# 24 products whose result nobody reads, in the last two full steps of an attention stage

## The chip, the cores and the metric

The kernel runs on one core of one Trainium2 chip. The metric is the device time of one execution in microseconds (us): from three runs of a kernel the median is taken. One further execution was taken by the profiler, and all durations below are from that one. TensorE has two clocks, 1.2 and 2.4 GHz; the profile gives the granted one as a share, 0.50 or 1.00, averaged over a stretch.

## The reference

The input x has 8 sequences of 256 tokens with 512 features. Three blocks follow each other, each adding to x: a mixture-of-experts layer, an attention layer, the mixture-of-experts layer again.

```python
x = x + 0.5 * ffn(layernorm(x), gate_w, expert_w)     # 8 experts 512 -> 512, top 2 of 8, softmax of the two
x = x + attn(layernorm(x), Wqk, bqk, Wv, bv, Wo, bo)  # 8 heads of 8 features, softmax over 256 keys
x = x + 0.5 * ffn(layernorm(x), gate_w, expert_w)
```

In the attention `scores = q @ k.T`, `attn = softmax(scores) / 8`, `out = attn @ v`, and `out @ Wo.T + bo` is added to x.

## The kernel before

**Three stages.** The first mixture layer normalises the tokens, routes each to two experts, gathers the rows by expert into 39 tiles of 128 (an indirect DMA each), multiplies each tile with its expert's weights, and scatters the result. The attention follows, then the second mixture layer with the same code. Each engine has its own program, written out by hand; engines meet only at semaphores. There is no planner.

**The attention** is a pipeline over the 8 sequences. `step(j)` runs for j from -2 to 8. In step j TensorE does four sequences' work at once, each for the part that exists: the *front* of sequence j + 2 (transposes of the normalised tokens, L1055, and the projections to q, k and v, L1288), the first scores of sequence j + 1, from which VectorE takes the row maxima (L1200, L895), the *core* of sequence j (scores again, with the maximum taken off, L1200; the exponential on ScalarE, L541; the product with v, `weighted`, L1221), and the *tail* of sequence j - 1 (transposes L1273 and L1294, the output projection L1235, the second layer's gate L1208). With 8 sequences the front ends with step 5 and the first scores with step 6, so that step 7 has core and tail alone, and step 8 the tail alone.

**Within a step** a loop over the 8 heads h sets TensorE's order by hand. Head h: core scores of h, first scores by the table `SCORED`, `weighted(h - 1)`, and then, at fixed heads, a piece of front or tail. `weighted(h - 1)` needs the exponential of head h - 1. The shapes differ: the scores use 32 rows of the array (32x128 weights), `weighted` uses 32 of its columns (128x32 weights); transposes and projections use 65 to 128 rows and 64 to 128 columns.

**The second layer's routing** is done meanwhile, a quarter at a time, on VectorE with small products on TensorE: `prefix(q)` (L1128 to L1132) counts tokens, VectorE's `place_...` pieces make the slots, `inverse(q)` (L1141) turns the slots into a list of rows. Quarter 2 falls into steps 7 and 8, quarter 3 behind step 8. Then `end()` writes the row numbers, GpSimd fetches the first rows by indirect DMA, and the second mixture layer begins.

**Unread products.** `fill(n, o)` (L1058 to L1061) issues n products of a 128x128 and a 128x512 piece of the weights into a bank that nobody reads. The kernel before has them in steps -2 and -1, in step 8 and around `prefix(3)` and `inverse(3)`, all on bank 7 in the attention. Nothing waits for them by a semaphore; but TensorE takes its instructions in order, and what stands behind waits until they are streamed.

Of the kernel before, what the change touches and what calls it, by code (L numbers as in the profile page):

```python
# [62 lines left out]
def build(nc, x, wqk, bqk, wv, bv, wo, bo, gate_w, expert_w, out):  # L63
# [5 lines left out]
    with ExitStack() as ctx:  # L69
# [6 lines left out]
        bank = [ctx.enter_context(nc.psum_tensor(f"bank{n}", [P, D], F32)) for n in range(8)]  # L76
# [137 lines left out]
        def has(lo, ahead):  # L214
            return 0 <= lo + ahead < BATCH
# [822 lines left out]
        def _(pe):  # L1038
# [14 lines left out]
            def turn_row(o, src):  # L1053
                for c in range(DC):
                    mm = nc.tensor.transpose(o[:, c * P:(c + 1) * P], src[:, c * P:(c + 1) * P], ident[:])  # L1055
                return mm

            def fill(n, o):  # L1058

                for _ in range(n):  # L1060
                    nc.tensor.matmul(o[:], w_hi[:, 0:P], w_hi[:, 0:D], start=True, stop=True)  # L1061
# [127 lines left out]
            def turn_heads(o, src):  # L1189

                src = src.rearrange("p b (s h) c -> p b s (h c)", s=SETS).bitcast(F32)
                for s in range(SETS):
                    for b in range(B):
                        mm = nc.tensor.transpose(o[:, (s * B + b) * P:(s * B + b + 1) * P], src[:, b, s, :], ident[:])  # L1194
                return mm

            def scores(o, stationary, moving, h):
                r, s = KR * (h % HS), h // HS
                for b in range(B):
                    mm = nc.tensor.matmul(o[:, b * SEQ:(b + 1) * SEQ], stationary[r:r + KR, s, b * P:(b + 1) * P],  # L1200
                                          moving[r:r + KR, s, :], start=True, stop=True)
                return mm

            def of_attention(t):

                for b in range(B):
                    at = GATE_AT + b * E
                    mm = nc.tensor.matmul(bank[OF_GATE[t]][:, at:at + E], ot[:, b, :], gate_o[:], start=True, stop=True)  # L1208
                mm.then_inc(A["m_out"], 1)

            def step(j):
                lo, odd = j, j % 2
                front, scored, core, tail = (has(lo, n) for n in (2, 1, 0, -1))
                f, s, t = j + 2, j + 1, j - 1

                def weighted(h):

                    pe.wait_ge(A["exp"], H * j + h + 1)
                    r, at = KR * (h % HS), (h // HS) * SEQ
                    for kb in range(B):  # L1220
                        mm = nc.tensor.matmul(bank[2][r:r + KR, at:at + SEQ], vaug[odd][:, kb, h, :],  # L1221
                                              probs[h % 2][:, kb * SEQ:(kb + 1) * SEQ], start=(kb == 0), stop=(kb == B - 1))
                    mm.then_inc(A["pv"], 1)

                for h in range(H):
                    if h == 1 and lo in RAMP:
                        fill(RAMP[lo][0], bank[7])
                    if tail and h == 5:
                        pe.wait_ge(A["o_sb"], t + 1)
                        if front:  # L1230
                            pe.wait_ge(A["base"], B * f + 1)
                        if lo == BATCH:
                            of_attention(t)
                        for b in (1, 0):
                            nc.tensor.matmul(bank[(3, 0)[b]][:], ot[:, b, :], wo_b[:], start=True, stop=True).then_inc(A["proj"], 1)  # L1235
                    if core:

                        if h == 0:
                            pe.wait_ge(A["q2_sb"], j + 1)
                        if h >= 2:  # L1240
                            pe.wait_ge(A["exp"], H * j + h - 1)
                        scores(bank[6 + h % 2], kt[odd], qt[odd], h).then_inc(A["st"], 1)
                    for g in SCORED[h] if scored else ():

                        if g == 0:
                            pe.wait_ge(A["kq_sb"], 2 * s + 2)
                        if g >= 2:
                            pe.wait_ge(A["max"], H * s + g - 1)
                        elif lo + 1 > 0:
                            pe.wait_ge(A["max"], H * s + g - 1)  # L1250
                            pe.wait_ge(A["q2_sb"], s)
                        scores(bank[4 + g % 2], qt[1 - odd], kt[1 - odd], g).then_inc(A["s"], 1)
                    if core and h >= 1:

                        if h == 1:
                            pe.wait_ge(A["v"], j + 1)
                            if lo > 0:
                                pe.wait_ge(A["ot_sb"], j)
                        weighted(h - 1)
                    if tail and h == 1:  # L1260

                        pe.wait_ge(A["ot_sb"], t + 1)
                        if lo > 1:
                            pe.wait_ge(A["x2"], B * t)
                            pe.wait_ge(A["logit"], t)
                        if lo in (4, 6):
                            pe.wait_ge(R[1]["took"], j - 2)
                        if lo in (5, 7):
                            pe.wait_ge(R[1]["sum"], (j - 3) // 2)
                        for b in range(B):  # L1270
                            for n in range(SETS):
                                at = (b * SETS + n) * P
                                mm = nc.tensor.transpose(bank[3][:, at:at + P], o_t[:, n, b, :], ident[:])  # L1273
                        mm.then_inc(A["o_nat"], 1)
                        if lo == BATCH:
                            inverse(2)
                            fill(2, bank[7])
                    if front and h in (1, 2):
                        b = h - 1
                        pe.wait_ge(A["xn"], B * f + b + 1)  # L1280
                        if lo > -2:
                            pe.wait_ge(A["kq_sb"], 2 * f)
                        turn_row(bank[b], xn2[b]).then_inc(A["tr"], 1)
                    if front and h in (3, 4):
                        b = h - 3
                        pe.wait_ge(A["xt"], B * f + b + 1)
                        for c in range(DC):
                            mm = nc.tensor.matmul(bank[b][:, 0:QK], xn2t[b][:, c * P:(c + 1) * P], wqkv[:, c, :],  # L1288
                                                  start=(c == 0), stop=(c == DC - 1))
                        mm.then_inc(A["qkv"], 1)  # L1290
                    if tail and h == 3:
                        pe.wait_ge(A["o"], t + 1)
                        for b in range(B):
                            mm = nc.tensor.transpose(bank[3][0:HD, b * P:(b + 1) * P], o_s[:, b, :], ident[:])  # L1294
                        mm.then_inc(A["o_tr"], 1)
                        if lo == BATCH:
                            fill(2, bank[7])
                    if lo == 7 and h == 4:
                        prefix(2)
                    if scored and h == 7:  # L1300
                        if lo == -1:
                            fill(4, bank[7])
                        pe.wait_ge(A["m_lo"], s + 1)
                        turn_heads(bank[5], q_exp[1 - odd]).then_inc(A["q2_tr"], 1)
                if lo in RAMP:
                    fill(RAMP[lo][1], bank[7])
                if front:
                    pe.wait_ge(A["qk_lo"], 3 * f + 3)
                    if tail:
                        pe.wait_ge(A["x2"], B * t + 1)  # L1310
                    for n, o in enumerate((k_exp, q_exp[odd])):
                        turn_heads(bank[n], o).then_inc(A["kq_tr"], 1)
                if core:
                    weighted(H - 1)
                if tail and lo < BATCH:
                    pe.wait_ge(A["x2"], B * t + B)
                    if lo in (3, 5):
                        prefix((j - 3) // 2)
                    if lo in (4, 6):
                        inverse((j - 4) // 2)  # L1320
                    of_attention(t)
# [8 lines left out]
            for j in range(-2, BATCH + 1):  # L1330
                step(j)
# [27 lines left out]
```

## Time and profile before

| what | value |
|---|---|
| median of three runs | 540.43 us (538.47, 540.43, 547.63) |
| the profiled execution | 542.68 us, of which the span from first to last instruction 540.9 us |
| TensorE busy | 495.7 us (92% of the span) |
| VectorE, GpSimd, ScalarE busy | 285.4, 220.5, 218.8 us |
| mean granted clock of TensorE | 0.949 |

In the profiled execution step 6 runs from 333.4 to 350.6 us, step 7 from 350.6 to 374.5 us, step 8 from there; the second mixture layer's first products start at 399.6 us. To find a step, look for L1208 in the timeline of TensorE, which ends steps 2 to 7. Where a row of the chain of waits says PE, TensorE was working or waiting in its own order; where it names another engine, TensorE stood for that one.

### The profile page before, as it was taken

The page shows a single profiled execution, that of the slowest core. Times are in us where ns is not written, and L with a number is a line of the kernel's source. Part 1 is how long each engine was busy: PE and PEld are TensorE (multiplying, and loading weights), DVE is VectorE, ACT ScalarE, POOL GpSimd, SP SyncE. Part 2 cuts the span into 40 slices and gives each one's busy share as a digit, 9 for nine tenths or more (in the row PEclk, how much of TensorE's full clock was granted, in tenths as well). Part 3 has the DMA queues.
Part 4 walks back from the last instruction along what each step waited for, and adds up shares of the span by engine and source line. Part 5 has one row for each costly group of instructions (what it writes and reads, how often), then busy time and mean ns, then how long its engine had stood idle before and what let it go on. Part 6 is the DMA issues. An engine that isn't in the chain of part 4 may idle for free.

```text
span 540.9 us, 8752 instructions
## 1 busy us (share of the span) xinstructions
PE 495.7 (92%) x2630; PEld 361.1 (67%) x2631; DVE 285.4 (53%) x818; ACT 218.8 (40%) x384; POOL 220.5 (41%) x280
## 2 busy tenths in 40 slices
PE   4989899999999998999999999999769999999970
PEld 4657678888888876655655565444558888888860
DVE  2487895224354656457567756625726322526254
ACT  2477383333333344446546555423113333333320
POOL 6440567666666521311111111101327666767630
PEclk9997999999999999999999999957879999999995
DMA  8997245558686410111100100100475556879756
GB/s 245 363 379 305 78 138 175 174 168 271 196 287 202 158 41 1 39 41 39 41 19 21 41 20 21 39 21 19 156 258 163 169 170 225 277 254 300 237 182 233
DMA packets 36318, 83.36 MB, mean 154 GB/s; under 512 B 7003, under 2 KB 7003, under 8 KB 36288
## 3 DMA queue, kind: packets, MB, share of 16 engines
q0 software_dynamic: 14720, 45.73, 25.8%
q1 hardware_dynamic: 21040, 37.23, 20.1%
q8 instruction: 16, 0.26, 0.2%
q14 instruction: 14, 0.11, 0.1%
q10 hardware_dynamic: 528, 0.02, 0.1%
HBM read 53.59 MB, written 33.03 MB: 160 GB/s over the span
## 4 chain that ended last, share of the span: by engine, by line
PE 85%; DVE 6%; DMA 4%; issue 2%; ACT 1%; POOL 1%; SPq 0%; POOLq 0%; DVEq 0%; ACTq 0%
PE bank L1171 13%; PE bank L1169 13%; PE bank L1170 13%; PE bank L1221 12%; PE bank L1055 9%; PE bank L1200 6%; PE bank L1288 5%; PE bank L1235 3%; PE bank L1061 3%; PE bank L1077 2%; DMA fbuf<-xn_rows,row_int 2%; PE bank L1194 2%; DMA fbuf<-y_rows 1%; PE bank L1273 1%; PE bank L1141 1%
## 5 line engine op out<-in xcount | busy, mean ns | idle before, releaser
L1169 PE MATMUL bank<-w_hi,rbuf 128*128 x312 | 129.1, 414 | 0.6 <-issue 0.3
L852 DVE TENSOR_TENSOR rbuf<-bank,rbuf 128x512 fp32r<-128x512 f32 x78 | 53.9, 691 | 138.6 <-ACT rbuf L487 138.6
L1171 PE MATMUL bank<-w_hi,rbuf 128*128 x312 | 123.0, 394 | 0.0
L1170 PE MATMUL bank<-w_lo,rbuf 128*128 x312 | 122.1, 391 | 0.0
L372 POOL DMA_INDIRECT fbuf<-xn_rows,row_int x78 | 80.4, 1031 | 85.9 <-ACT fbuf L493 35.5
L493 ACT COPY fbuf<-bank 128x512 f32<-128x512 f32 x78 | 45.8, 587 | 157.6 <-PE bank L1171 157.5
L378 POOL DMA_INDIRECT y_rows<-fbuf,row_int x78 | 89.5, 1147 | 37.2 <-issue 20.9
L1221 PE MATMUL bank<-fbuf,vaug 128*32 128x256 f32 x256 | 71.3, 407 | 4.0 <-POOL vaug L417 2.7
L895 DVE TENSOR_REDUCE rmax<-bank 128x2 f32<-128x512 f32 x64 | 43.2, 689 | 51.7 <-PE bank L1200 51.3
L1171 PEld LDWEIGHTS bank<-w_hi,rbuf 128*128 128x128 f32 x312 | 58.6, 188 | 13.3
L1169 PEld LDWEIGHTS bank<-w_hi,rbuf 128*128 128x128 f32 x312 | 58.9, 189 | 11.0 <-issue 1.1
L1170 PEld LDWEIGHTS bank<-w_lo,rbuf 128*128 128x128 f32 x312 | 59.0, 189 | 10.6
L1055 PE MATMUL bank<-ident,fbuf 128*128 128x128 f32 x376 | 57.6, 277 | 7.6 <-DMA fbuf<-xn_rows,row_int 7.4
L541 ACT ACTIVATE fbuf<-bank 128x512 f32<-128x512 f32 x64 | 37.5, 597 | 60.7 <-PE bank L1200 59.7
L1055 PEld LDWEIGHTS bank<-ident,fbuf 128*128 128x128 f32 x376 | 46.1, 142 | 22.0 <-issue 10.9
L487 ACT CAST rbuf<-bank 128x512 fp32r<-128x512 f32 x78 | 46.0, 589 | 20.3 <-PE bank L1055 20.3
L329 POOL TENSOR_SCALAR veps<-mv 128x2 f32<-128x2 f32 (+1 forms) x12 | 2.7, 224 | 114.3 <-DVE mv L596 114.2
L878 DVE SCALAR_TENSOR_TENSOR xres<-fbuf,w_tok,xres 128x512 f32<-128x512 f32 x52 | 38.6, 747 | 11.6 <-DMA fbuf<-y_rows 9.9
L1221 PEld LDWEIGHTS bank<-fbuf,vaug 128*32 128x32 f32 x256 | 23.8, 113 | 28.7 <-issue 6.2
L1200 PEld LDWEIGHTS bank<-rbuf 32*128 32x128 f32 x256 | 24.1, 189 | 22.8 <-issue 15.0
L1200 PE MATMUL bank<-rbuf 32*128 32x256 f32 x256 | 37.8, 327 | 1.0 <-ACT rbuf L564 1.0
L1061 PE MATMUL bank<-w_hi 128*128 128x512 f32 x90 | 29.0, 468 | 0.0
(212 smaller groups left out, 546.9 us busy)
## 6 DMA issues: line engine op xcount, KB each, us to landing
fbuf<-y_rows SPq DMA_DIRECT2D x44, 256.0 KB, 3.7
w_raw<-in_L_ffn_expert_w POOLq DMA_DIRECT2D x8, 1024.0 KB, 10.0
xres<-in_L_attn_x SPq DMA_DIRECT2D x4, 1024.0 KB, 11.3
xn_rows<-fbuf SPq DMA_DIRECT2D x16, 256.0 KB, 6.6
xn_rows<-w_raw SPq DMA_DIRECT2D x16, 256.0 KB, 2.0
out<-xres SPq DMA_DIRECT2D x16, 256.0 KB, 4.4
o_t<-y_rows SPq DMA_DIRECT2D x12, 256.0 KB, 5.9
w_raw<-in_L_ffn_expert_w SPq DMA_DIRECT2D x3, 1024.0 KB, 5.5
```

Source lines behind the costliest of these rows:

```text
L372: nc.gpsimd.indirect_dma_start(out=row[g % U], out_offset=None, in_=xn_rows, in_offset=bass.IndirectOffsetOnAxis(ap=row_int[:, g:g + 1], a ...
L378: nc.gpsimd.indirect_dma_start(out=y_rows, out_offset=bass.IndirectOffsetOnAxis(ap=row_int[:, NT + g:NT + g + 1], axis=0), in_=y_out[g % U ...
L487: nc.scalar.copy(xt_hi[s], bank[s][:]).then_inc(F[k]["hi"], 1)
L493: nc.scalar.copy(y_out[s], bank[U + s][:]).then_inc(F[k]["y"], 1)
L852: nc.vector.tensor_tensor(xt_lo[s], bank[s][:], xt_hi[s].bitcast(F32), ALU.subtract).then_inc(F[k]["lo"], 1)
L1055: mm = nc.tensor.transpose(o[:, c * P:(c + 1) * P], src[:, c * P:(c + 1) * P], ident[:])
L1061: nc.tensor.matmul(o[:], w_hi[:, 0:P], w_hi[:, 0:D], start=True, stop=True)
L1169: nc.tensor.matmul(bank[U + s][:], xt_hi[s][:, cols], w_hi[:, w_cols(off, c)], start=(c == 0), stop=False)
L1170: nc.tensor.matmul(bank[U + s][:], xt_hi[s][:, cols], w_lo[:, w_cols(off, c)], start=False, stop=False)
L1171: mm = nc.tensor.matmul(bank[U + s][:], xt_lo[s][:, cols], w_hi[:, w_cols(off, c)], start=False, stop=(c == DC - 1))
L1200: mm = nc.tensor.matmul(o[:, b * SEQ:(b + 1) * SEQ], stationary[r:r + KR, s, b * P:(b + 1) * P], moving[r:r + KR, s, :], start=True, stop= ...
L1221: mm = nc.tensor.matmul(bank[2][r:r + KR, at:at + SEQ], vaug[odd][:, kb, h, :], probs[h % 2][:, kb * SEQ:(kb + 1) * SEQ], start=(kb == 0), ...
```

## The change

In step 6 one unread product is issued after each of the 8 heads' work, into bank 1; in step 7 two after each head, into bank 5. Bank 1 belongs to the front, which has ended with step 5; bank 5 holds first scores and transposed q, which have no use after the start of step 7.

```diff
@@ -1297,6 +1297,8 @@
                             fill(2, bank[7])
                     if lo == 7 and h == 4:
                         prefix(2)
+                    if lo in (6, 7):
+                        fill(lo - 5, bank[(1, 5)[lo - 6]])
                     if scored and h == 7:
                         if lo == -1:
                             fill(4, bank[7])
```

These lines stand in TensorE's loop over h, so `lo` is the step's number. The other engines' programs are the same.

TensorE at the start of step 6 (`rbuf` holds q and k, `w_hi` the weights that the unread products use, L1061):

```order
 L1208 MATMUL bank<-gate_o,ot 128x8 x2
-L1200 MATMUL bank<-rbuf 128x256 x8
+L1200 MATMUL bank<-rbuf 128x256 x4
+L1061 MATMUL bank<-w_hi 128x512
+L1200 MATMUL bank<-rbuf 128x256 x4
 L1221 MATMUL bank<-fbuf,vaug 32x256 x2
 L1273 MATMUL bank<-ident,o_t 128x128 x4
+L1061 MATMUL bank<-w_hi 128x512
 L1200 MATMUL bank<-rbuf 128x256 x6
 L1221 MATMUL bank<-fbuf,vaug 32x256 x2
```

The first product stands between the scores of head 0 and those of head 1, so ahead of the first `weighted`; the second stands between the transposes of the tail and the scores of head 2.

TensorE at the start of step 7:

```order
 L1208 MATMUL bank<-gate_o,ot 128x8 x2
-L1200 MATMUL bank<-rbuf 128x256 x4
+L1200 MATMUL bank<-rbuf 128x256 x2
+L1061 MATMUL bank<-w_hi 128x512 x2
+L1200 MATMUL bank<-rbuf 128x256 x2
 L1221 MATMUL bank<-fbuf,vaug 32x256 x2
 L1273 MATMUL bank<-ident,o_t 128x128 x4
-L1200 MATMUL bank<-rbuf 128x256 x2
-L1221 MATMUL bank<-fbuf,vaug 32x256 x2
+L1061 MATMUL bank<-w_hi 128x512 x2
+L1200 MATMUL bank<-rbuf 128x256 x2
+L1221 MATMUL bank<-fbuf,vaug 32x256 x2
```

Here the pairs stand in the same places; from head 2 on, each pair comes between one head's `weighted` and the next head's scores. The last pair stands ahead of the step's last `weighted`.

## Rows read from the trace of the kernel before

**Rows 1.** The page, part 2: granted clock in 40 slices.

```profile
PEclk9997999999999999999999999957879999999995
```

**Rows 2.** The page, part 4: the chain that ended last, by engine.

```profile
PE 85%; DVE 6%; DMA 4%; issue 2%; ACT 1%; POOL 1%; SPq 0%; POOLq 0%; DVEq 0%; ACTq 0%
```

**Rows 3.** Busy time by stretch: TensorE, its weight loads, VectorE, ScalarE, GpSimd, then clock.

```profile
196.34:212.56 16.22, 14.04 (x81) 10.46 (x79) 8.63 (x25) 6.61 (x13) 1.42 (x5) 1.00 0.09 31
333.37:350.63 17.26, 16.73 (x91) 8.76 (x91) 12.25 (x37) 7.62 (x13) 1.41 (x4) 1.00 0.08 30
350.63:352.56 1.93, 1.16 (x9) 0.65 (x8) 1.29 (x14) 1.09 (x2) 0.48 (x3) 1.00 0.02 4
352.56:373.04 20.48, 20.48 (x56) 8.41 (x56) 7.91 (x33) 5.35 (x9) 1.36 (x4) 0.50 0.07 26
386.70:390.11 3.41, 3.41 (x15) 2.83 (x16) 2.65 (x12) 0.00 (x0) 1.23 (x2) 0.50 0.50 158
```

**Rows 4.** Chain of waits, step 6: start us, length us, engine and line.

```profile
335.67 0.59 PE bank L1273 x4
...
340.09 0.34 PE bank L1294 x2
...
341.84 1.91 PE bank L1235 x4
...
346.59 0.43 PE bank L1200 x2
347.02 0.98 PE bank L1221 x4
```

**Rows 5.** Chain of waits, step 7.

```profile
351.91 1.25 PE bank L1221 x4
353.15 1.05 PE bank L1273 x4
354.20 0.72 PE bank L1200 x2
354.92 1.84 PE bank L1221 x4
...
359.33 0.57 PE bank L1294 x2
...
362.77 3.62 PE bank L1235 x4
...
372.25 1.77 PE bank L1221 x8
```

**Rows 6.** Timeline of TensorE, steps 1, 6 and 7: in brackets idle before, and until whom.

```profile
253.15 0.73 PE L1200 MATMUL bank<-rbuf 32*128 32x256 f32 x6
...
334.64 1.02 PE L1221 MATMUL bank<-fbuf,vaug 128*32 128x256 f32 x4 [0.53 <-POOL vaug L417]
...
336.18 1.16 PE L1200 MATMUL bank<-rbuf 32*128 32x256 f32 x6
...
351.91 1.25 PE L1221 MATMUL bank<-fbuf,vaug 128*32 128x256 f32 x4 [0.77 <-ACT fbuf L541]
```

**Rows 7.** Chain of waits: unread products in steps -2, -1 and 8.

```profile
194.21 2.30 PE bank L1061 x10
...
198.60 1.13 PE bank L1061 x4
...
376.15 0.50 PE bank L1061 x2
```

**Rows 8.** Timeline of TensorE: behind `inverse(3)`.

```profile
386.61 0.80 PE L1141 MATMUL bank<-w_raw 128*128 128x39 f16 x8 [2.43 <-DVE w_raw L770]
387.21 3.89 PE L1061 MATMUL bank<-w_hi 128*128 128x512 f32 x10
```

**Rows 9.** Timeline of VectorE, step 7: first and last row of quarter 2's work.

```profile
362.88 0.19 DVE L731 TENSOR_TENSOR w_raw<-bank,w_raw 128x32 f32<-128x32 f32 x1 [6.88 <-PE bank L1132]
...
370.04 0.30 DVE L596 BATCH_NORM_AGGREGATE mv<-w_raw 128x2 f32<-128x6 f32 x2
```

**Rows 10.** Chain of waits behind step 8.

```profile
377.34 0.61 PE bank L1208 x4
...
388.58 7.57 DMA fbuf<-xn_rows,row_int
```

## The prediction

> **What bounds the kernel now.** I read the chain of waits first: 85% of it is TensorE [rows 2], so a microsecond of TensorE's own order is, nearly everywhere, a microsecond of the time. The row of granted clocks came second. It stands near full speed but for a dip at two thirds of the span [rows 1], where the attention ends. Cut into stretches, the dip is this: through step 6 the clock is 1.00; after a stretch of 1.93 us at the start of step 7, in which TensorE is busy for only 1.16 us, it falls to 0.50 and stays there for 20.48 us, up to the last products of the step [rows 3]. In these 20.48 us TensorE is never idle, and VectorE and ScalarE are busy for 7.91 and 5.35 us. So step 7 is bound by TensorE at the lower of its two levels, 1.2 GHz, and the same products cost about twice what they cost in step 6: the weighted product 1.84 against 0.98 us, the output projection 3.62 against 1.91 us [rows 4, 5].
>
> What follows hangs on the end of step 7: the tail in step 8, the gate product at 377.34 us, VectorE's last quarter of routing, and the fetch of the first rows [rows 10]. So a shift of step 7's end is a shift of the end of the kernel.
>
> **What a full clock would give.** Piece by piece, half-speed length less full-speed length [rows 4, 5]: five whole weighted products, 5 x (1.84 - 0.98) = 4.30; the first one, partly slow, 1.25 - 0.98 = 0.27; six scores, 6 x (0.72 - 0.43) = 1.74; four transposes, 1.05 - 0.59 = 0.46; two transposes, 0.57 - 0.34 = 0.23; the output projection, 3.62 - 1.91 = 1.71. The last two weighted products took 1.77 together, already mostly fast, against 2 x 0.98: 0.19 to the other side. Sum 8.5 us. It can't be more than half of 20.48.
>
> **What the 24 products cost.** In a row of ten one takes 2.30 / 10 = 0.23 us at full clock; four between two scores take 1.13 us, which is 0.21 more than 4 x 0.23, for changing to other weights and back; a pair beside transposes takes 0.50 [rows 7]. So one alone costs between 0.23 and 0.23 + 0.21 = 0.44, a pair between 0.46 and 0.67. No row shows one alone between a weighted product and a score. I take 0.40 and 0.65, near the upper ends, since the nearest row, the four between scores, carries the change of weights too.
>
> Step 6: the first of its 8 stands before a wait of 0.53 us for GpSimd [rows 6], and is free; were that wait gone, it would cost its 0.40. The second and third stand ahead of scores that wait for VectorE's maxima: six took 1.16 there, 0.73 in step 1 [rows 6]. I credit 0.3 of these 0.43. So 7 x 0.40 - 0.3 = 2.5 us.
>
> Step 7: the first pair stands before the wait of 0.77 us for the exponential of head 0 [rows 6], which doesn't depend on it: free, and 0.65 if that cover were gone. The other seven have no cover, since TensorE has no idle time there: 7 x 0.65 = 4.55 us.
>
> Together 7.0 us; by the ends, 7 x 0.23 + 7 x 0.46 = 4.8, and with no cover at all 8 x 0.44 + 8 x 0.67 = 8.9.
>
> **Who could be late next.** In step 7 at full clock VectorE's work on quarter 2 starts behind `prefix(2)` and takes 370.34 - 362.88 = 7.5 us [rows 9]. TensorE has behind it a pair, the projection, three rounds of scores, weighted product and pair, and one weighted product: 0.65 + 1.91 + 3 x (0.43 + 0.98 + 0.65) + 0.98 = 9.7 us. VectorE stays ahead. ScalarE's exponential and store copies, 5.35 us in 20.48, fit as well. The unread products add no semaphore and no DMA, and their banks have no reader in these steps. SyncE's and GpSimd's queues keep their order.
>
> **Does the clock hold?** This decides. For it: at the start of the attention, where unread products stand between scores, TensorE is busy for 14.04 of 16.22 us, less densely than in step 6, and the clock is 1.00 throughout [rows 3]. The fall comes behind the thinnest stretch, and the first pair fills most of its 0.77 us of idle time. Ten unread products behind the wait of 2.43 us end a low stretch of 3.41 us [rows 3, 8]. Against it: the projection, 3.62 us of wide products in the midst of the low stretch [rows 5], did not raise the clock. If it falls, a pair per head may not bring it back.
>
> The Trainium skill, "TensorE: Matmul & The Clock Gate", section "HAM oscillation — how this bites in real kernels", puts the fall down to stretches in which TensorE idles between bursts of products. Here the trace differs: the longest idle time ahead of the fall is 0.77 us [rows 6], and 20.48 us without any did not bring the clock back [rows 3]. By that rule products added to a TensorE that is already busy would leave the clock as it is, and the time would be that of the first rival.
>
> **Forecast: the clock holds** through steps 6 and 7. 542.68 - 8.5 + 7.0 = 541.2 us against the profiled execution's own 542.68. That execution stands 2.25 us above the median of the three runs, 540.43; against the median the same sum is 538.9. Where the 2.25 us lie I can't see, part of it surely in how long other low stretches last, so I take the middle: **540.0 us**. Its own range, with the ends of the costs, is 536 to 543.
>
> **Rivals.**
> 1. *The clock falls all the same, and the products are paid at half speed* (slower than before). Place: step 7, behind the wait for head 0's exponential. At half clock one of a row takes 3.89 / 10 = 0.39 [rows 8]; a pair 0.78 to 1.0, so 0.9 x 7 = 6.3 us, and 2.5 in step 6: 551.5 against the profiled run, 549.2 against the median. The projection that raised nothing speaks for it, the start of the attention against it.
> 2. *It holds for half of the stretch.* Saved 4.3, paid 7.0 and some 0.9 more for the pairs at half speed: +3.6, so 546.3 or 544.0. This also gives the point that decides the sign: the products have to remove 7.0 / 8.5, over four fifths of the low stretch, to earn their own cost. With less than that the change loses.
> 3. *The products are nearly free* (0.23 each, no change of weights to pay): 542.68 - 8.5 + 4.8 = 539.0, or 536.7 against the median. The 1.13 us for four speak against it [rows 7].
> 4. *The change doesn't do what it says*: the rows of TensorE's order show all 8 and 16; I give this nothing.
>
> **Numbers.** Chances: forecast 0.58, rival 1 0.20, rival 2 0.12, rival 3 0.10. The range is 534.5 to 547.5: it takes in the forecast, rivals 2 and 3 on either base, and some 2 us for other low stretches, such as the one ahead of the second layer, that may begin earlier or later; it leaves rival 1 out. Two per cent, about what a measurement of this kernel can tell from no change, is 10.8 us. Faster by over 2% would be below 529.6; no case reaches it, since all of the low stretch is worth 8.5 us: 0.03 for what I don't see. Slower by over 2% is above 551.2: the upper end of rival 1, 0.07. Within 2%: 0.90.
>
> **What the changed profile would show.** The granted clock at 1.00 from step 6 to step 8; weighted products of step 7 at 0.98; the waits of 0.53 and 0.77 us shorter by what now stands there; step 7, from the first scores to the gate product, near 20 us where it was 24; L1061 pairs that take 0.65 from their start to the next scores. A low stretch anywhere in step 7 of over 4 us would make the forecast wrong, and so would a pair that costs 0.9 at full clock, or VectorE named as the one that TensorE waits for in front of the gate product.

## The result and the profile after

The change made the kernel slightly slower. Twenty executions of each gave 542.93 us (median; 539.42 to 550.36) with the change and 540.87 us (533.73 to 547.63) before. The ratio is 1.0084, with a 95% interval of 1.005 to 1.0118; it leaves out executions over 1.5% above the fastest of their kernel (8 of the twenty of before, 2 of the change), which by the granted clocks of the runs below are mostly those in which the clock was low longest, the very thing the change is about, so that means over all executions stand beside it here and below. They are 543.4 against 540.7 us, 2.8 us more.

The profiled execution of the change took 543.99 us, its span 542.2. The row of granted clocks, part 2 of the page, answers to [rows 1]:

```profile
PEclk9987999999999999999999979999969999999995
```

The broad dip at two thirds is gone; a small one stands a few slices earlier. Stretches of the changed kernel, columns as in [rows 3], cut where the gate product L1208 starts, so that the lines are step 5, the low stretch in it, step 6, step 7, and the way to the second layer:

```profile
311.44:335.42 23.98, 23.45 (x126) 13.92 (x123) 12.45 (x49) 11.12 (x22) 2.06 (x6) 0.86 0.06 23
313.86:320.69 6.83, 6.83 (x26) 4.09 (x26) 2.99 (x17) 2.17 (x4) 0.00 (x0) 0.50 0.00 0
335.42:354.69 19.27, 19.27 (x104) 10.21 (x101) 12.27 (x37) 8.12 (x14) 2.22 (x8) 1.00 0.07 27
354.69:374.20 19.51, 19.51 (x89) 9.55 (x86) 9.19 (x47) 6.61 (x12) 1.38 (x5) 1.00 0.08 28
374.20:399.94 25.74, 16.34 (x87) 12.23 (x87) 14.08 (x68) 4.47 (x7) 5.35 (x8) 0.85 0.43 156
```

Steps 5, 6 and 7 of the trace of before, cut in the same way:

```profile
311.93:332.85 20.92, 20.39 (x126) 12.20 (x123) 12.37 (x49) 11.13 (x22) 2.06 (x6) 1.00 0.07 26
332.85:350.13 17.28, 16.75 (x96) 8.78 (x93) 12.25 (x37) 8.03 (x14) 1.26 (x6) 1.00 0.08 30
350.13:373.95 23.82, 23.05 (x73) 9.89 (x70) 9.21 (x47) 6.50 (x12) 2.35 (x7) 0.57 0.06 23
```

So the change did there what was forecast: full clock in both steps, step 6 longer by 2.0 us, step 7 shorter by 4.3 us, 2.3 us gained. Yet the gate product that ends step 7 starts at 374.20 us, where before it was 373.95. The gain was spent ahead of it: the clock fell in step 5, for 6.83 us, and step 5 took 23.98 us, where the trace of before has 20.92. The change does not touch step 5. The rest, about 1 us, comes behind: the low clock at the second layer's start lasts to 402.6 us, where before it ends at 400.4. Two single traces, then, differ by more than the edit, and the question is what an execution of either kernel usually does.

### The profile page after: what moved, and what is told of

The parts are those of the page before. It is cut to its first block, busy times and chain, and to the rows that moved or that the text cites. A ratio compares the mean times of both kernels' runs of the same rounds, so it can differ in the third digit from the quotient of the medians.

```text
span 542.2 us, 8800 instructions
## 1 busy us (share of the span) xinstructions
PE 497.0 (92%) x2654; PEld 363.5 (67%) x2655; DVE 285.2 (53%) x818; ACT 218.7 (40%) x384; POOL 220.7 (41%) x280
## 4 chain that ended last, share of the span: by engine, by line
PE 84%; DVE 7%; DMA 4%; issue 2%; ACT 1%; POOL 1%; SPq 0%; POOLq 0%; DVEq 0%; ACTq 0%
PE bank L1171 13%; PE bank L1169 13%; PE bank L1170 13%; PE bank L1221 12%; PE bank L1055 9%; PE bank L1200 6%; PE bank L1288 5%; PE bank L1061 3%; PE bank L1235 2%; PE bank L1077 2%; DMA fbuf<-xn_rows,row_int 2%; PE bank L1194 2%; DMA fbuf<-y_rows 1%; PE bank L1141 1%; PE bank L1273 1%
## 5 line engine op out<-in xcount | busy, mean ns | idle before, releaser
L1221 PE MATMUL bank<-fbuf,vaug 128*32 128x256 f32 x256 | 68.2, 389 | 2.7 <-POOL vaug L417 2.1
L1061 PE MATMUL bank<-w_hi 128*128 128x512 f32 x114 | 37.2, 449 | 0.0
```

## The experiments

Theory A: the fall of the clock in step 7 is an event of some executions. The trace of before was one of them; the 24 products are paid in each. Theory B: every execution of before falls there, and the change loses elsewhere. Theories A1 and A2 differ on which of the products keep the clock.

The executions, with the spread of granted clocks. A block begins with a row `before`, its own executions of the kernel before from the same chip; different blocks are from different chips. Not in it are the single executions before_fifth (534.81 us), before_sixth (534.97) and after_third (548.98), beside which one of before took 541.17 us at a clock of 0.956, and the twenty of the result:

| kernel | executions | lowest, mean, highest us | granted clock |
|---|---|---|---|
| before | 27 | 533.2, 539.2, 547.3 | 0.940 to 0.971 |
| before_again | 12 | 533.2, 539.2, 546.7 | 0.943 to 0.971 |
| six_only | 10 | 535.9, 540.0, 550.4 | 0.938 to 0.969 |
| seven_only | 6 | 538.8, 540.5, 542.4 | 0.961 to 0.966 |
| gap_only | 12 | 533.7, 536.0, 537.9 | 0.959 to 0.971 |
| before | 30 | 532.4, 537.0, 548.4 | 0.938 to 0.975 |
| heads_1_to_7 | 6 | 541.5, 542.6, 543.1 | 0.956 to 0.966 |
| gap_seven | 12 | 533.4, 535.3, 537.8 | 0.961 to 0.968 |
| gap_all | 12 | 532.7, 533.9, 536.4 | 0.965 to 0.972 |
| gap_all_lead | 12 | 531.5, 532.7, 534.5 | 0.973 to 0.981 |
| before | 20 | 532.5, 540.8, 549.0 | 0.935 to 0.971 |
| after_again | 6 | 540.9, 542.4, 544.2 | 0.963 to 0.967 |
| gap_all_plus | 9 | 538.2, 539.8, 540.8 | 0.964 to 0.974 |
| before_third | 9 | 533.8, 538.1, 543.3 | 0.946 to 0.971 |
| before | 9 | 533.4, 538.9, 546.6 | 0.940 to 0.971 |
| before_fourth | 8 | 534.3, 538.9, 547.2 | 0.942 to 0.964 |

### Is the profiled execution of before a typical one?

The kernel before, unchanged, again: `before_again`, then `before_third` and `before_fourth`, and two single executions. With the trace read for the prediction these make six traces.

> The kernel before, unchanged, to see whether its profiled execution was a typical one. Theory A (the fall of the clock at the step 6/7 boundary is an event of some executions, so the profiled execution lost 8.5 us that many executions don't lose): ratio 1.000, times spread over 534 to 547 us, and the mean granted clock of the runs spreads with them (near 0.965 at 534 to 536, near 0.95 at 542 and above); a second profile may well have no fall of 20 us at 352 us, or one elsewhere. Theory B (every execution falls there, and the change loses because its products cost more or because they take the clock away elsewhere): the second profile falls again at about 352 us for about 20 us, and the runs' clocks lie close to 0.949 whatever the time.

> The kernel before, for a third profile. In two profiles of two the clock fell in step 7, while of 66 timed executions about one in three had a granted clock under 0.957. Theory A: with about two chances in three no fall in step 7, which then takes 14.9 us without any unread product, at a total of 533 to 538 us. Theory B: step 7 falls again and takes 23.8 us.

> The kernel before once more, for a profile of an execution without the fall. Three profiles of three fell in step 7, while the granted clocks of the timed executions split in two groups (0.961 and up at 532 to 539 us; 0.957 and down at 540 us and up). Theory A: even chances of a step 7 of 14.9 us at full clock and a total of 533 to 537 us; with a fall again, 23.8 us, 540 us and up and a clock under 0.957, which would leave the undisturbed execution of before unseen in a trace. Theory B: a fall in step 7 whatever the total.

> The kernel before, one look. Theory A: even chances of a profile in which step 7 takes 14.9 us at full clock, with a total of 533 to 537 us; or again 23.8 us with 540 us and more. Theory B: step 7 takes 23.8 us at any total.

> As the run ahead of it, a second look: even chances of either case under theory A, 23.8 us under theory B.

The times and the clocks move together: of the 27 executions in the first block those up to 536.3 us have 0.962 to 0.971, those from 542.9 us on 0.940 to 0.953. But the traces of before_again, before_third and before_fourth all showed the fall again: with the first that made four of four, where I had expected a fall in one of three to one of two. Only the fifth and the sixth trace show the other case. before_again, steps 5, 6 and 7 and the low stretch in step 7:

```profile
312.00:335.98 23.98, 23.45 (x126) 13.92 (x123) 12.46 (x49) 11.13 (x22) 2.06 (x6) 0.86 0.06 23
335.98:353.25 17.27, 16.74 (x97) 8.78 (x93) 12.26 (x37) 8.02 (x14) 1.25 (x6) 1.00 0.08 30
353.25:377.07 23.82, 23.05 (x73) 9.95 (x70) 9.20 (x47) 6.50 (x12) 2.34 (x7) 0.57 0.06 23
355.86:376.34 20.48, 20.48 (x56) 8.61 (x57) 7.91 (x33) 5.35 (x9) 1.36 (x4) 0.50 0.07 26
```

before_fifth (534.81 us), steps 5, 6 and 7:

```profile
311.61:334.09 22.48, 21.95 (x125) 13.12 (x123) 12.36 (x49) 11.12 (x22) 2.06 (x6) 0.92 0.07 24
334.09:351.37 17.28, 16.75 (x97) 8.79 (x93) 12.24 (x37) 8.04 (x14) 1.27 (x6) 1.00 0.08 30
351.37:366.33 14.96, 14.19 (x73) 6.82 (x70) 8.99 (x46) 6.49 (x12) 0.97 (x3) 1.00 0.10 37
```

The program is the same, instruction for instruction, and step 7 takes 14.96 us in the one and 23.82 us in the other; before_sixth has 14.97. So the low stretch costs 8.9 us, and executions of before without it exist: theory B is out. The thin stretch at the start of step 7 is there in both; this is before_fifth's timeline of TensorE at the start of step 7, with the same idle time as in [rows 6], and no fall behind it:

```profile
351.86 0.50 PE L1200 MATMUL bank<-rbuf 32*128 32x256 f32 x4
353.14 1.02 PE L1221 MATMUL bank<-fbuf,vaug 128*32 128x256 f32 x4 [0.77 <-ACT fbuf L541]
```

How often it falls differs from block to block. Counting executions of before at a clock of 0.957 and under, 12 of 27, 6 of 30, 12 of 20 and 4 of 9; not all of these need be falls in step 7, since only a trace tells where. For the twenty of before in the result no clocks are on record.

### The two halves of the change

```diff
+                    if lo == 6:
+                        fill(1, bank[1])
```

> Only the 8 single products of step 6. From the changed kernel's profile step 6 took 19.25 us against 17.26: a price of 2.0 us. Theory A: the price is paid in every execution, and the thin stretch ahead of step 7 is as it was, so the fall is about as frequent as before: 1.8 to 2.2 us slower, ratio 1.003 to 1.005. Theory B: 2.0 us slower and always a fall in step 7.

```diff
+                    if lo == 7:
+                        fill(2, bank[5])
```

> Only the 16 products of step 7. Price by the changed kernel's profile: step 7 at full clock 19.0 us against some 14.8 (23.3 less 8.5), 4.2 to 4.8 us. Theory A: the fall in step 7 is gone or short, worth 3 to 5 us on average over executions: the ratio lies at 0.999 to 1.004. Theory B, with a fall in every execution of before: 8.5 less 4.5, so 4 us faster, ratio 0.993.

six_only: steps 6 and 7, and the low stretch:

```profile
332.47:351.75 19.28, 19.28 (x105) 10.22 (x101) 12.29 (x37) 8.12 (x14) 2.23 (x8) 1.00 0.07 27
351.75:374.42 22.67, 21.89 (x74) 9.37 (x71) 9.20 (x47) 6.49 (x12) 1.37 (x5) 0.62 0.07 24
354.75:371.81 17.06, 17.06 (x47) 6.95 (x46) 7.90 (x33) 4.75 (x8) 0.21 (x1) 0.50 0.08 31
```

The eight products cost 2.0 us and do not keep the clock in step 7: it falls there for 17.06 us, and among ten executions clocks go down to 0.938. Their ratio is 1.0054 (1.0004 to 1.0105). The means differ by 0.9 us, less than the 1.8 to 2.2 expected; only two of the ten have a clock of 0.957 or less, where before has 12 of 27, so fewer low ones were met. As expected under theory A, the lower part of the times has moved up (535.9 against 533.2 us) and the upper has not come down.

seven_only: steps 6 and 7:

```profile
333.71:350.96 17.25, 16.72 (x96) 8.79 (x93) 12.25 (x37) 8.02 (x14) 1.24 (x6) 1.00 0.08 30
350.96:370.50 19.54, 19.54 (x90) 9.55 (x88) 9.19 (x47) 6.62 (x12) 2.36 (x7) 1.00 0.08 28
```

Step 7 at full clock with 16 products takes 19.54 us, 4.6 us more than the 14.96 without. No execution of six is under 0.961, none under 538.8 us: the products cut off the long executions and the short ones alike. The means differ by 1.3 us (1.0024); the ratio, formed as in the result, is 1.0118 (1.0088 to 1.0149), mostly the price, and above the 0.999 to 1.004 expected, which only the means meet.

### The change again

> The change again, beside the next two. From the profiles so far a step 6 and a step 7 at full clock take 17.27 and 14.90 us, with the change's products 19.27 and 19.51: a price of 6.6 us that every execution pays. Theory A (before falls in step 7 in some executions only, each worth 8.9 us): mean 2 to 5 us above the mean of before, the lowest execution some 6 us above the lowest of before. The second profile shows step 7 at 19.5 us and full clock again; falls only ahead of step 6. Theory B (each execution of before falls): mean 2 us below.

> The change, one look for a third profile. Theory A: step 6 and step 7 at 19.3 and 19.5 us and full clock, as in the two others, whatever falls ahead of step 6; no gain comes with a total over 539 us, since the price of 6.6 us is always there. A fall within step 7 in spite of the products would be a third case, with step 7 near 28 us.

after_again: mean 1.5 us above before, less than the 2 to 5 expected, since in that block over half the executions of before had a low clock: if all of its 12 low executions in 20 fell in step 7, at 8.9 us each, an estimate is 6.6 - 5.3 = 1.3 us. Its lowest is 8.4 us above the lowest of before, where some 6 were expected. Its trace has step 6 at 19.27 and step 7 at 19.52 us, at full clock. after_third took 548.98 us. Its step 6, the low stretch in it, and step 7:

```profile
335.53:359.36 23.83, 23.83 (x105) 12.20 (x101) 12.33 (x37) 8.12 (x14) 2.21 (x8) 0.79 0.06 22
338.25:348.49 10.24, 10.24 (x34) 4.99 (x32) 5.09 (x18) 1.59 (x4) 0.00 (x0) 0.50 0.00 0
359.36:378.87 19.51, 19.51 (x89) 9.55 (x87) 9.18 (x47) 6.61 (x12) 1.38 (x5) 1.00 0.08 28
```

I had not expected this: with a product per head, step 6 fell all the same, 2.7 us behind its start, and paid 4.6 us on top of its price of 2.0. No idle time explains it: TensorE was busy for all 23.83 us of the step, and its last wait ahead of the fall, 0.53 us in step 5, had ended 24.9 us earlier. A fall in step 6 is in none of the six traces of before. Two of the result's twenty executions of the change, 548.72 and 550.36 us, have the same low clock of 0.953; they have no trace, so where they fell is not known. Step 7 was at full clock in all three traces of the change.

### The price alone, and which products keep the clock

`heads_1_to_7` leaves out the products at head 0:

```diff
+                    if lo in (6, 7) and h:
+                        fill(lo - 5, bank[(1, 5)[lo - 6]])
```

> The change without its three products at head 0 (7 single ones in step 6, 7 pairs in step 7 remain). Theory A1 (what keeps the clock through steps 6 and 7 is what is added in the thin stretch at the start of a step; the other 21 products only cost): the fall at the step 6/7 boundary comes as often as before, the 6 to 7 us are paid on top: mean 5 to 7 us above the mean of before, single executions up to 553 us. Theory A2 (21 products spread over the steps keep or bring back the clock by themselves): as the change, no execution with a granted clock under 0.95, lowest executions some 6 us above the lowest of before.

`gap_only` has the products of head 0 alone, but behind the scores of head 1, where TensorE waits for the first `weighted`; `gap_seven` only the two of step 7; `gap_all` one in each of steps 0 to 6 too; `gap_all_plus` is `gap_all` with the lines of `heads_1_to_7`:

```diff
+                        if h == 1 and lo in (6, 7):               # gap_only
+                            fill(lo - 5, bank[(1, 5)[lo - 6]])
+                        if h == 1 and lo == 7:                    # gap_seven
+                            fill(2, bank[5])
+                        if h == 1:                                # gap_all
+                            fill(2 if lo == 7 else 1, bank[5 if lo == 7 else 1])
                         weighted(h - 1)
```

> Only the products at head 0 (one in step 6, two in step 7), moved behind the scores of head 1, ahead of the wait of the first weighted product (0.53 us in step 6, 0.77 us in step 7 in the profile of before), so that they lie in idle time. Price 0 to 0.4 us. Theory A: if filling the gap is enough to keep the clock, 3 to 5 us faster (ratio 0.991 to 0.995); if it isn't, ratio 1.000 with falls as in before. Theory B: if it is enough, 8 us faster (0.985).

> Only the two products in the idle time ahead of step 7's first weighted product. Theory A1: the fall at the start of step 7 is gone; all executions between 533 and 538 us but for those with a fall in step 6, mean 2.5 to 3.5 us under before, within 0.5 us of the version with the product of step 6 as well. Theory A2: a pair is too little, the spread of before (533 to 547 us) comes back.

> One product in the idle time ahead of the first weighted product in each of steps 0 to 6, two in step 7. Theory A1: the fall at the step 4/5 boundary (313 to 322 us in three profiles, worth 1.3 to 2.7 us) goes too: mean 0.5 to 1.5 us under that of the version with steps 6 and 7 alone, no execution over 537 us. Theory A2: no difference to before but for 0 to 1 us of price.

> The 21 products of the change at heads 1 to 7, on top of the version that has one product (two in step 7) in the idle time at the start of every step. There the clock was held already, so nothing is left to gain: the difference to that version (mean 533.9 us) is the price alone. From the steps of the profile of heads 1 to 7 alone, 18.96 - 17.27 + 19.26 - 14.90 = 6.0 us: 539.5 to 540.5 us, spread as narrow as there (4 us). If the products paid for themselves by something other than the clock: under 538 us.

gap_all, steps 5, 6 and 7:

```profile
311.17:332.01 20.84, 20.82 (x126) 12.36 (x124) 12.37 (x49) 11.12 (x22) 2.05 (x6) 1.00 0.07 26
332.01:349.29 17.28, 17.27 (x97) 8.97 (x94) 12.26 (x37) 8.02 (x14) 1.26 (x6) 1.00 0.08 30
349.29:364.19 14.90, 14.88 (x75) 7.11 (x72) 9.00 (x46) 6.51 (x12) 1.01 (x3) 1.00 0.10 37
```

All three steps are at full clock, at the lengths they have without any product: in idle time the products are free. gap_seven's timeline at the start of step 7, beside that of before_fifth above, shows where they went; the brackets are gone, and from the first scores to the first weighted product it is 1.18 us where it was 1.28:

```profile
353.65 0.50 PE L1200 MATMUL bank<-rbuf 32*128 32x256 f32 x4
354.08 0.73 PE L1061 MATMUL bank<-w_hi 128*128 128x512 f32 x2
354.83 1.05 PE L1221 MATMUL bank<-fbuf,vaug 128*32 128x256 f32 x4
```

In all 36 executions of gap_only, gap_seven and gap_all the clock is 0.959 or higher and the time under 538 us. The means are 3.2, 1.7 and 3.1 us under before. gap_only's is as expected; gap_seven's is less than the 2.5 to 3.5 expected: in its block before has a low clock in only 6 of 30. The ratios, formed as in the result, are 1.001 (0.9973 to 1.0047), 0.9988 (0.9952 to 1.0024) and 0.9977 (0.9945 to 1.0009): in these neither a gain nor a price is clear of noise.

One rival has to be weighed here: that a fall in step 5 spares step 7. Step 5 fell in the two traces of before without a fall in step 7, and also in those of seven_only, gap_only, gap_seven, heads_1_to_7 and in all three of the change. Such a trace alone does not show that the products held the clock. But before_again fell in both steps, and gap_all's trace in neither; and none of the 36 executions of gap_only, gap_seven and gap_all has a clock of 0.957 or less, where before has 12 of 27 and 6 of 30.

gap_all_plus, steps 6 and 7:

```profile
332.26:351.22 18.96, 18.95 (x105) 9.96 (x101) 12.26 (x37) 8.04 (x14) 2.24 (x8) 1.00 0.08 29
351.22:370.40 19.18, 19.16 (x89) 9.25 (x86) 9.21 (x47) 6.50 (x12) 1.37 (x5) 1.00 0.07 28
```

With the clock held already, the 21 products at heads 1 to 7 cost 1.7 and 4.3 us, together 6.0, and the mean goes from 533.9 to 539.8 us, by 5.9, though the two means are from different chips. That is the price by itself, as expected.

heads_1_to_7 stays undecided between its two theories. Its trace has step 6 at 18.96 and step 7 at 19.26 us at full clock, and none of six executions is under 0.956, which speaks for A2, that the 21 keep the clock without the three at head 0. But its mean is 5.6 us above before, within A1's 5 to 7, this trace has a fall in step 5, and six executions are few where one in five of the block's has a low clock. Its lowest execution lies 9.1 us above before's, not 6; the trace has low stretches in step 5 and at the second layer's start beside the price.

### A version that beats both

```diff
             prefix(3)
-            fill(14, bank[7])
+            fill(23, bank[7])
             inverse(3)
-            fill(10, bank[7])
+            fill(34, bank[7])
```

> The same, and the unread products behind the attention made longer (14 to 23 ahead of the last inverse, 10 to 34 behind it), so that TensorE has work through the waits of 2.4 and 5 to 7 us there. In four profiles the clock is low for the first 3 to 6 us of the second mixture layer, where a product takes 0.43 instead of 0.23 us. If the clock holds: 2 to 3 us faster than without, 530 to 532 us in the undisturbed executions. If the longer rows delay the last inverse or the first rows' transposes, no gain or a loss of up to 2 us.

In the other traces TensorE idles ahead of the last inverse and ahead of the second layer, and the layer's first transposes run at the low clock (374.20 to 399.94 above, at 0.85 on the whole). On top of gap_all the longer rows fill that time. Timeline of TensorE; the wait of 2.43 us of [rows 8] is now 0.38, that for the first rows 1.33:

```profile
378.73 0.80 PE L1141 MATMUL bank<-w_raw 128*128 128x39 f16 x8 [0.38 <-DVE w_raw L770]
379.32 7.98 PE L1061 MATMUL bank<-w_hi 128*128 128x512 f32 x34
388.63 0.63 PE L1055 MATMUL bank<-ident,fbuf 128*128 128x128 f32 x4 [1.33 <-DMA fbuf<-xn_rows,row_int]
```

The clock is 1.00 from 80 us, in the first layer, to the last products. The mean is 532.7 us against 537.0 before (the change was not run in this block; in the others its means lie above those of before), the highest of twelve executions 534.5; the ratio is 0.9945 (0.9922 to 0.9969). Against gap_all the mean is 1.2 us lower, less than the 2 to 3 expected.

## Why the prediction was wrong

It forecast 540.0 us, a little faster than before. The time, 542.93, lies within the range, but the sign was wrong. By its steps:

- **What bounds the kernel: right for the execution it was read from, wrong as a statement on the kernel.** "Step 7 is bound by TensorE at the lower of its two levels" holds where the clock falls. In before_fifth and before_sixth step 7 is at 2.4 GHz.
- **The step that failed: the 8.5 us, counted in full.** Its size was good: 23.82 - 14.96 = 8.9 us. But it is there in some executions only, while the price is there in all. The term should have been 8.9 times the share of executions that fall. The prediction's own rule for the sign, that over four fifths of the low stretch have to be removed, was put to one execution; put to the mean over executions it says: with less than 6.6 / 8.9, three in four, falling, the change loses. By the clocks it is at most 12 of 20 in any block of the table.
- **The spread was in view.** The three times of before spread over 9 us, as much as the low stretch is worth, and the profiled execution lay 2.25 us above their median. The text took "the middle" instead of asking whether the low stretch was the cause of the spread. The missing rival: the fall comes and goes, the cost stays. Without the fall before takes 542.68 - 8.9 = 533.8 us, and the change 533.8 + 6.6 = 540.4: slower by 6.6.
- **The prices: right in sum, in part by errors that cancel.** 7.0 forecast, 6.6 measured: step 6 2.0 for 2.5, step 7 4.6 for 4.55. Between a weighted product and scores a pair takes 0.65 us (360.22 in the chain below), one alone 0.42, close to the forecast 0.65 and 0.40. Beside transposes and the projection they take less. The second and third product of step 6 cost nothing together, not 0.5, since the scores behind them went from 1.16 to 0.73 and from 0.86 to 0.51 us: more credit than the 0.3.
- **The free ones: not free.** The first product of step 6 stands between four scores and four, and these take 0.73 us each where all eight took 0.74 in the trace of before. From the first scores to the first weighted product it is 1.75 us, where it was 1.27 (333.37 to 334.64). Behind all eight, as in gap_only, it does lie in the idle time, and step 6 takes 17.26 us. The first pair of step 7 makes the same stretch there 1.51 us, where before_fifth has 1.28.
- **The clock holds: right in the three traces for step 7, not always in step 6** (after_third). The evidence cited for it, that the fall comes behind the thinnest stretch, bore out for step 7: two products in that stretch's idle time do what the pairs after every head were meant to do. It doesn't cover the fall in step 6, which had no idle time ahead of it.
- **Who is late next: right.** No wait for VectorE ahead of step 7's gate product; the one of 0.4 us in step 8 is as before.

Rows of the changed kernel on the two points on prices; first the timeline of TensorE at the start of step 6:

```profile
335.94 0.73 PE L1200 MATMUL bank<-rbuf 32*128 32x256 f32 x4
336.60 0.50 PE L1061 MATMUL bank<-w_hi 128*128 128x512 f32 x1
337.03 0.73 PE L1200 MATMUL bank<-rbuf 32*128 32x256 f32 x4
337.69 1.05 PE L1221 MATMUL bank<-fbuf,vaug 128*32 128x256 f32 x4
```

The chain of waits in steps 6 and 7, one alone and one pair:

```profile
341.21 0.42 PE bank L1061
...
359.24 0.98 PE bank L1221 x4
360.22 0.65 PE bank L1061 x2
```

Weighted products of step 7 are at 0.98, as the prediction said a held clock would show.

The rule on idle stretches in the Trainium skill, "TensorE: Matmul & The Clock Gate", section "HAM oscillation — how this bites in real kernels", is at odds with these traces: the idle time is 0.77 us with the fall and without it, and step 6 of after_third fell with none for 24.9 us. The runs agree with it in so far as filling the 0.77 us left no execution of gap_seven's twelve under 0.961. The Trainium skill, "TensorE: Matmul & The Clock Gate", section "What's actually happening", says of the start of a kernel that the moment at which the clock rises varies from run to run. Here the fall in the middle of the kernel varies too: step 7 falls in four traces of before and not in two.

What stays open: what decides in a given execution whether it falls; whether the 21 products at heads 1 to 7 would hold the clock without a fall in step 5; why step 6 fell with a product per head in after_third; and how many of the result's own executions of before fell in step 7.

## What to carry to other kernels

A low clock seen in one profile is one execution: before a saving is taken from it, look at whether the times and granted clocks of the other executions split into groups, and weigh the saving by the share that falls, since what is added to prevent it is paid every time. Put unread products where TensorE waits anyway, behind everything that is ready, and not between products that run side by side: three of them there kept the clock of all 12 executions at 0.959 or higher and cost nothing, where 24 cost 6.6 us.

## What the runs showed of the hardware

The same instructions with the same waits run at 2.4 GHz in one execution and at 1.2 GHz for 20.48 us in the next, a matter of 8.9 us in 535. In step 7 it stayed low that long while TensorE was busy without a break. In step 5, which has the front's transposes and projections besides, the low stretches seen were 6.83 us or shorter; whether that work is the reason, no run shows. In after_third the clock fell, for 10.24 us, after TensorE had been busy without a break for 24.9 us.
